# A graph kernel on one core: VectorE's step in another order, rounds in line, clears moved, and filler matmuls

## The edit

The comparisons of VectorE's step are put in another order: `onehots_s` comes first, the comparison for `ohH` stands by itself, and the four of `ohC` are spread among the other operations. VectorE's clear of the last part of `C`, so far behind the first one-hots, is cut up: the columns that held `hT` are cleared by GpSimd (partitions 64 to 127) and by a transfer on SyncE's queue (0 to 63), the rest by VectorE in two parts during the preparation. TensorE gets `keep_running`, matmuls of the identity with itself whose products nobody reads, at six places. On TensorE the ten rounds are written out, where eight of them were in a loop of four passes with two rounds each.

```diff
--- before.py
+++ after.py
@@ -157,6 +157,7 @@
         TAILF = SCOLS + 9 * 1024
         T0 = CCOLS - 2 * TAILF
         T1 = CCOLS - 2 * 4 * 2 * BATCH
+        TA = T0 + 2 * SCOLS
         EARLY = [0, 8800, 14600, 20400, T0 - 8000, T0]
         LATE = T0 - 8000
         r = Region(C[:, T0:T0 + 2 * TAILF].bitcast(F32))
@@ -213,7 +214,7 @@
         pw_loaded = [sem(f"pw_loaded{i}") for i in range(2)]
         cst_made, s_pqr, s_pq2 = [sem(f"cst_made{u}") for u in range(2)], sem("s_pqr"), sem("s_pq2")
         s_pool, scales_made = sem("s_pool"), sem("scales_made")
-        s_clear0, s_clear1, s_clears, s_dcol = sem("s_clear0"), sem("s_clear1"), sem("s_clears"), sem("s_dcol")
+        s_clear0, s_clear1, s_clears, s_clear2, s_dcol = sem("s_clear0"), sem("s_clear1"), sem("s_clears"), sem("s_clear2"), sem("s_dcol")
         s_pq1 = sem("s_pq1")
         s_b3, s_b3p = sem("s_b3"), sem("s_b3p")
         ohT_made, ohS_made = sem("ohT_made"), sem("ohS_made")
@@ -354,6 +355,7 @@
             store_table(q_tab, 0, 16, BLOCKS, s_qtab)
             sp.wait_ge(s_clear0, 1)
             sp.dma_start(sT[0:80, :], C[0:80, 0:2 * SCOLS].bitcast(F32)).then_inc(s_clears, 16)
+            sp.dma_start(C[0:64, T0:TA].bitcast(F32), C[0:64, 0:2 * SCOLS].bitcast(F32)).then_inc(s_clears, 16)
             sp.wait_ge(s_pq2, 11)
             store_table(p_tab, 1, 0, 16, s_ptab)
             sp.wait_ge(s_pq2, 14)
@@ -458,8 +460,11 @@
             for m in (ident, identb):
                 G.affine_select(out=m[:, :], in_=m[:, :], compare_op=ALU.not_equal, fill=1.0, base=0,
                                 pattern=[[-1, P]], channel_multiplier=1).then_inc(s_const, 1)
-            for n in range(2):
-                G.memset(C[:, EARLY[n]:EARLY[n + 1]].bitcast(F32), 0.0).then_inc(s_clear0, 1)
+            G.memset(C[:, EARLY[0]:EARLY[1]].bitcast(F32), 0.0).then_inc(s_clear0, 1)
+            g.wait_ge(s_clear0, 1)
+            G.memset(C[64:P, T0:TA].bitcast(F32), 0.0).then_inc(s_clear2, 1)
+            g.wait_ge(s_clear2, 1)
+            G.memset(C[:, EARLY[1]:EARLY[2]].bitcast(F32), 0.0).then_inc(s_clear0, 1)
             G.memset(C[:, EARLY[2]:EARLY[3]].bitcast(F32), 0.0).then_inc(s_clear0, 1)
             g.wait_ge(s_keyN, 1)
             step = (EARLY[4] - EARLY[3]) // 16 * 2
@@ -782,6 +787,11 @@
             link(V.tensor_tensor(b3rest[64:96], b3rest[64:96], b3p[64:96, :, :], ALU.subtract))
             V.tensor_copy(b3p[64:96, :, :], b3rest[64:96]).then_inc(s_b3p, 1)
 
+            dve.wait_ge(s_evac, COLS_AT + 2 + 7)
+            dve.wait_ge(s_gen, 32)
+            V.memset(C[:, TA:TA + 4 * 4 * BATCH].bitcast(F32), 0.0).then_inc(s_clear, 1)
+            dve.wait_ge(s_evac, FILLS.index(("key", 1)) + 1 + 7)
+            V.memset(C[:, TA + 4 * 4 * BATCH:T1].bitcast(F32), 0.0).then_inc(s_clear, 1)
             dve.wait_ge(s_evac, PRE + 7)
             dve.wait_ge(s_qtab, 32)
             dve.wait_ge(s_ptab, 32)
@@ -812,16 +822,19 @@
                 V.tensor_tensor(ohL[:, s, :, :], iota_l[:, :].unsqueeze(1).to_broadcast([P, TILES, P]),
                                 locol[:, bass.ds(i, 1), :].rearrange("p o j -> p (o j)").unsqueeze(2).to_broadcast([P, TILES, P]),
                                 ALU.is_equal)
+
+            def onehots_hi(i, s):
+
                 V.tensor_tensor(ohH[:, s, :, :], iota_l[:, 0:HI].unsqueeze(1).to_broadcast([P, TILES, HI]),
                                 hicol[:, bass.ds(i, 1), :].rearrange("p o j -> p (o j)").unsqueeze(2).to_broadcast([P, TILES, HI]),
                                 ALU.is_equal)
 
-            def onehots_c(i, s, u):
+            def onehots_c(i, s, j):
 
                 kcol = key[:, bass.ds(i, 1), :].rearrange("p o j -> p (o j)")
-                for j in (2 * u, 2 * u + 1):
-                    last = V.tensor_scalar(ohC[:, s, j, :], iota_c[:, :], kcol[:, j:j + 1], None, ALU.is_equal)
-                last.then_inc(ohC_made[u], 1)
+                made = V.tensor_scalar(ohC[:, s, j, :], iota_c[:, :], kcol[:, j:j + 1], None, ALU.is_equal)
+                if j % 2:
+                    made.then_inc(ohC_made[j // 2], 1)
 
             def node(v):
                 return nc.s_assert_within(v, 0, NODES - 1, skip_runtime_bounds_check_because=CLAMPED)
@@ -854,39 +867,43 @@
                 V.tensor_tensor(w, SEG[0:HID + 1, :], w, ALU.add).then_inc(seg_added, 1)
 
             def cleared():
-                dve.wait_ge(s_gen, 32)
-                V.memset(C[:, T0:T1].bitcast(F32), 0.0).then_inc(s_clear, 1)
-                dve.wait_ge(s_clear, 2)
+                dve.wait_ge(s_clear, 3)
                 dve.wait_ge(s_clear0, 11)
                 dve.wait_ge(s_clear1, 2)
-                dve.wait_ge(s_clears, 16)
+                dve.wait_ge(s_clears, 32)
+                dve.wait_ge(s_clear2, 1)
 
             def step(i, s, loads):
 
 
                 ahead = loads is not None
+                onehots_s(i, s)
                 if ahead:
                     onehots_p(i + 1, 1 - s, loads)
-                onehots_s(i, s)
                 if later(i, 1):
                     base = bases_for(i)
                 if later(i, 2):
                     add_sums(i - 2, base[0])
                 if ahead:
                     onehots_lo(i + 1, 1 - s)
+                    onehots_c(i + 1, 1 - s, 0)
+                    onehots_hi(i + 1, 1 - s)
+                    onehots_c(i + 1, 1 - s, 1)
                 if later(i, 1):
                     add_count(i - 1, 0, base[1])
                 if ahead:
-                    onehots_c(i + 1, 1 - s, 0)
-                    onehots_c(i + 1, 1 - s, 1)
+                    onehots_c(i + 1, 1 - s, 2)
                 if later(i, 1):
                     add_count(i - 1, 1, base[2])
+                if ahead:
+                    onehots_c(i + 1, 1 - s, 3)
 
             def edges():
                 onehots_p(0, 0, 16)
                 onehots_lo(0, 0)
-                onehots_c(0, 0, 0)
-                onehots_c(0, 0, 1)
+                onehots_hi(0, 0)
+                for j in range(TILES):
+                    onehots_c(0, 0, j)
                 cleared()
                 for i in range(3):
                     step(i, i % 2, 16 * ((i + 1) // 2 + 1))
@@ -1136,6 +1153,11 @@
 
         @block.tensor
         def _(pe):
+            def keep_running(bank, n):
+
+                for _ in range(n):
+                    T.matmul(bank, identb[:, :], identb[:, :].unsqueeze(1).to_broadcast([P, 4, P]), start=True, stop=True, skip_group_check=True)
+
             pe.wait_ge(s_const, 11)
             for f, (what, n) in enumerate(FILLS):
                 bank = banks[f % 8]
@@ -1143,6 +1165,7 @@
                     pe.wait_ge(s_evac, f - 7 if f - 8 < PQ_AT else f)
                     if FILLS[f - 8][0] == "pq":
                         pe.wait_ge(s_pqr, FILLS[f - 8][1] + 8)
+                keep_running(bank, {COLS_AT: 12, COLS_AT + 2: 2, COLS_AT + 4: 6}.get(f, 0))
                 if what == "hT":
                     pe.wait_ge(s_h, 1 if n < 3 else 2)
                     for k, b in enumerate(groups(n)):
@@ -1269,9 +1292,11 @@
                         last.then_inc(turns, 1)
 
 
+            keep_running(H1[1], 8)
             pe.wait_ge(s_clear0, 1)
             T.matmul(DEG, identb[:, :], C[:, 0:HI], start=True, stop=False, skip_group_check=True)
             general(pe, edges, edges_general)
+            keep_running(H2, 10)
             pe.wait_ge(edges_done, 1)
 
 
@@ -1297,6 +1322,7 @@
                     bank, k = (banks[6], b) if b < MB else (banks[7], b - MB)
                     last = T.matmul(bank[:, k * (FEAT + 1):(k + 1) * (FEAT + 1)], sT[0:HID + 1, b * P:(b + 1) * P], w4s[:, :], start=True, stop=True)
             last.then_inc(m_done, 1)
+            keep_running(banks[4], 16)
             pe.wait_ge(turn_a, ALONE)
             pe.wait_ge(turn_d, ALONE)
             pe.wait_ge(dmx, 1)
@@ -1333,11 +1359,8 @@
                         node_group(t, tp, n, range(0, BLOCKS), True, True).then_inc(o_done, 1)
 
             pe.wait_ge(y_set, 1)
-            iteration(0, 0)
-            with pe.Fori(0, (ITERS - 2) // 2) as m:
-                iteration(2 * m + 1, 1)
-                iteration(2 * m + 2, 0)
-            iteration(ITERS - 1, (ITERS - 1) % 2)
+            for t in range(ITERS):
+                iteration(t, t % 2)
             pe.wait_ge(flag2_set, 1)
             large = pe.value_load(flags[0:1, 1:2], min_val=0, max_val=1)
             with pe.If(large > 0):
```

## What the kernel has to compute

```python
h = maximum(_layernorm(x), 0)
# layer 1, for each edge (j = src, i = dst)
msg = concatenate([h_i, h_j - h_i])
m = relu(relu(relu(msg @ W1 + b1) @ W2 + b2) @ W3 + b3) @ W4 + b4
x = x + segment_sum(m, i) / maximum(count(i), 1)
# layer 2
h = maximum(_layernorm(x), 0)
deg = maximum(segment_sum(ones, src), 1)
w = rsqrt(deg[src] * deg[dst]); out = h
for _ in range(10):
    out = segment_sum(w * out[dst], src) * 0.9 + h * 0.1
x = x + out / gamma
```

## The kernel as it stood

| | |
|---|---|
| median of 3 runs | 1423.46 us (1417.68 to 1434.27) |
| profiled execution, its own time | 1434.14 us |
| its span | 1432.2 us |
| TensorE matmul busy | 1316.1 us (92%) |
| VectorE busy | 980.9 us (68%) |
| ScalarE busy | 630.8 us (44%) |
| GpSimd busy | 808.4 us (56%) |
| mean granted clock of TensorE | 0.96 |
| granted clock at 24 to 78 us of the span | 0.50 |
| granted clock at 84 to 1000 us | 1.00 |
| granted clock at 1056 to 1104 us | 0.50 |

### Its profile

One profiled execution on the slowest core, in us unless ns is written; L12 is line 12 of the kernel. 1 busy time (PEld: TensorE's weight loads), 2 busy tenths in 40 slices (PEclk: granted clock), 3 DMA queues, 4 the chain that ended last, 5 costly groups with the idle time before them and its releaser, 6 DMA issues.

```text
span 1432.2 us, 45037 instructions
## 1 busy us (share of the span) xinstructions
PE 1316.1 (92%) x15085; PEld 955.7 (67%) x15085; DVE 980.9 (68%) x2694; ACT 630.8 (44%) x1084; POOL 808.4 (56%) x818
## 2 busy tenths in 40 slices
PE   3699999999999999999999999999987899899998
PEld 3466555555665665556665566565567799899998
DVE  8667777777777777777776777777746846676564
ACT  5456555555555555555555555555533800000000
POOL 6667777777777777777777777777723100000000
PEclk8599999999999999999999999999975999999999
DMA  5322333333333333323333333333320000000000
GB/s 135 87 55 64 63 63 63 63 63 63 63 64 62 63 64 63 62 63 63 66 64 62 63 63 64 64 62 63 63 32 1 0 3 3 4 4 3 4 3 14
DMA packets 132361, 71.19 MB, mean 50 GB/s; under 512 B 99744, under 2 KB 118823, under 8 KB 132210
## 3 DMA queue, kind: packets, MB, share of 16 engines
q0 software_dynamic: 25088, 38.59, 13.4%
q1 hardware_dynamic: 106438, 31.02, 10.3%
q10 hardware_dynamic: 764, 0.50, 0.1%
HBM read 64.73 MB, written 4.27 MB: 48 GB/s over the span
## 4 chain that ended last, share of the span: by engine, by line
POOL 37%; PE 28%; issue 18%; DMA 8%; DVE 4%; SPq 3%; ACT 1%; POOLq 0%; DVEq 0%; ACTq 0%
POOL work L476 37%; PE psum L1316 19%; DMA work<-q_tab,idx 4%; DMA idx<-idx_d 3%; SPq L377 3%; PE psum L1287 2%; PE psum L1168 2%; PE psum L1195 1%; PE psum L1188 1%; DVE work L971 1%; PE psum L1218 1%; PE psum L1298 1%; PE psum L1209 1%; DVE C L858 0%; PE psum L1155 0%
## 5 line engine op out<-in xcount | busy, mean ns | idle before, releaser
L476 POOL DMA_INDIRECT work<-q_tab,idx x784 | 769.3, 981 | 251.2 <-issue 220.1
L1316 PE MATMUL psum<-sT,C 128*128 128x96 bf16 x6250 | 269.6, 207 | 12.8 <-DVE sT L1056 8.9
L1316 PEld LDWEIGHTS psum<-sT,C 128*128 128x128 bf16 x6250 | 268.8, 98 | 13.6 <-DVE sT L1056 9.4
L609 ACT ACTIVATE work<-psum 128x500 bf16<-128x500 f32 x392 | 230.2, 587 | 91.9 <-PE psum L1218 79.4
L823 DVE TENSOR_SCALAR work<-iota_c,key 128x500 bf16<-128x500 f16 x784 | 245.5, 374 | 0.0
L1218 PE MATMUL psum<-work 128*128 128x500 bf16 x784 | 241.3, 375 | 0.0
L1195 PE MATMUL psum<-work,w2s 64*128 64x512 f32 x392 | 223.8, 651 | 0.0
L1168 PE MATMUL psum<-identb,work 128*64 128x128 bf16 x2352 | 170.6, 223 | 45.9 <-DMA work<-q_tab,idx 42.1
L1209 PEld LDWEIGHTS psum<-work 128*65 128x65 f32 x1568 | 108.9, 140 | 150.7 <-issue 150.1
L1168 PEld LDWEIGHTS psum<-identb,work 128*64 128x64 bf16 x2352 | 140.6, 111 | 94.3 <-DMA work<-q_tab,idx 94.0
L1188 PE MATMUL psum<-w3s,work 128*128 128x64 f32 x1568 | 199.9, 271 | 0.0
(11 more groups left out here) (150 smaller groups left out, 1000.7 us busy)
## 6 DMA issues: line engine op xcount, KB each, us to landing
work<-rel_d SPq DMA_DIRECT2D x196, 96.0 KB
work<-q_tab,idx POOLq DMA_INDIRECT x784
work<-p_tab SPq DMA_DIRECT2D x392, 12.0 KB
idx<-idx_d SPq DMA_DIRECT2D x196, 2.0 KB
sT<-C SPq DMA_DIRECT2D x1, 1000.0 KB, 9.5
q_tab<-work SPq DMA_DIRECT2D x1, 768.0 KB, 4.9
p_tab<-work SPq DMA_DIRECT2D x1, 768.0 KB, 8.9
q_tab<-work SPq DMA_DIRECT2D x1, 432.0 KB, 5.0
```

What stands on the lines that cost most here:

```text
L476: G.indirect_dma_start(out=gat[:, q, j, :, :].rearrange("p k f -> p (k f)"), out_offset=None, in_=q_tab, in_offset=bass.IndirectOffsetOnAx ...
L609: A.activation(cst[:, u, :], CP[u][:, 0:PCOLS], ACT.Copy).then_inc(cst_made[u], 1)
L1316: last = T.matmul(banks[n][:, o:o + 3 * FEAT], C[:, b * PITCH + m * P:b * PITCH + (m + 1) * P], y3[tp][:, b, :, :].rearrange("p k f -> p ( ...
```

## A guess before measuring

GpSimd's gathers were taken to pace the batches at about 5.1 us. Start 9, turning 2, rounds 11 and reordered step 1 summed to 23 us gained, 1423.5 to 1400 us, range 1380 to 1419.

## Timing with the edit

Change in run time: -0.82%.

| | before | after |
|---|---|---|
| median | 1423.12 us (8 runs, 1417.68 to 1434.27) | 1411.22 us (8 runs, 1408.23 to 1415.27) |
| ratio to before | | 0.9918, 95% interval 0.9894 to 0.9943 |
| profiled execution, its span | 1432.2 us | 1407.7 us |
| mean granted clock | 0.960 | 0.982 |

The kernel became 0.8% faster, 11.7 us by the ratio (0.0082 of 1423), where 23 us were forecast.

A forecast was written before the change was run, and what follows sets the result against it.

The forecast's parts named there:

- The rounds: TensorE's ten rounds: gaps at the three jumps back read as the jump; written in line, about 11 us go.
- The start: Before and in the first batches: 7 - 3.5 + 5, about 9 us gained.
- 7 us for VectorE's clear: Start: the 7.0 us clear ending just before batch 1 moves into VectorE's waits for a transfer and leaves the path.
- 5 for TensorE's earlier high clock: Batches 1 to 3: fillers and earlier start bring 2.4 GHz some batches sooner, up to 3.5 us each; 5 taken.
- 3.5 for the new transfer: Start: the 0.8 MB clearing transfer ahead of the p_tab stores takes back an estimated 3 to 4 us.
- The fillers: Start and turning: fillers help bring 2.4 GHz sooner; ten at clock 0.50 may hold up the first turn by 2 us.
- the turning: Turning of the matrix, between batches and rounds: first turn maybe 2 us later, later turns gain; 2 us gained.
- The reorder: VectorE's step in the batches: work moves inside its slack, sum unchanged, GpSimd perhaps less disturbed; 1 us gained.
- The feared 0.2 us a batch: Rival: reorder lengthens each of 196 batches by 0.2 us, costing 39 us, time 1439 us; slower given 0.05.

## Review

### Why the prediction was right on the rounds and wrong on the start

**The rounds, right.** The forecast read gaps of 2.9 and 1.1 us at each of three jumps back in TensorE's loop as the cost of the jump, 11 us in all. That holds, and it is the main cause of the measured gain. With only the rounds written out, the kernel before took 1412.5 us, 0.9937 of before (0.9915 to 0.9959), and with all of the change but the rounds it took 1421.0 us, 0.9986 of before. So the jumps are worth about 9 to 10 of 12 us. In the three profiles with the loop TensorE stood 9.4 to 11.0 us without a matmul in the rounds; its matmuls there took 269.4 to 269.6 us in sum, in line 265.8 to 267.9, in part because after five of the nine gaps the granted clock was 0.50 for some us. The profile named VectorE's last step as what ended the gap, since its end and the first matmul lay 0.05 us apart at the first jump. At the other two they lay 0.03 and 0.31 us apart, in a kernel with the loop put back a matmul started 0.04 us before that step ended, and with the rounds in line TensorE worked on through the same 2.8 us of VectorE's work.

What TensorE waits for can be read from the queue that carries instructions, in transfers of 16 KB. In each of the nine gaps one starts, 0.2 to 0.7 us after the last matmul. The kernels with the loop had 59 to 62 such transfers in the whole span, those in line 55 or 56, so the loop's body was not kept from one pass to the next. In the batches TensorE also runs in a loop, of four batches a pass, with 328 matmuls and weight loads: there was no such transfer from 95 to 1040 us in any profile, and no gap over 0.9 us between 100 and 1030 us. So it is not the jump by itself that costs, but the jump back over a body that has to be loaded again. The Trainium skill's page "Advanced Engine Details and Errata", section "ISA Cache", gives TensorE 128 KB of instruction cache in lines of 16 KB and 256 instructions; the estimate from that page is 2048 instructions, and a pass of two rounds has 2500 (1250 matmuls and their weight loads). By that rule the start of the loop is no longer there after a jump back. The traces agree: the pass of 2500 is loaded again, with 2.8 to 3.3 us without a matmul at each jump, and the pass of 328 is not. The size at which this begins they do not show.

**The start, wrong: the failed step.** The forecast added 7 us for VectorE's clear and 5 for TensorE's earlier high clock, took off 3.5 for the new transfer, and had 9 us. All that the change holds beside the rounds is worth 2 us (0.9986, 0.9963 to 1.0009), where 12 had been forecast. The step that failed is the pricing: the forecast had itself said that GpSimd's gathers set the pace, and then it priced what TensorE gains. The kernel after ended its batches at 1049.5 us, and the three profiles of kernels with before's start at 1055.6, 1052.3 and 1049.5. The 5 us for an earlier high clock were not there reliably either: in the first profile of after the clock rose at 56.3 us and batch 3 came at 67.9 (75.2 and 78.6 in two profiles of before), but with only the rounds put back into their loop, and so with the same start, the clock rose at 69.4 us and batch 3 came at 73.9. The gathers moved the same way in every profile: with the new transfer in its place the first one of batch 2 started at 52.1 to 55.8 us, where with before's start it was 47.6 to 48.3. The new 0.8 MB transfer stood ahead of the two `p_tab` stores, which landed in 12.9 to 13.6 us in place of 8.9 to 9.4, and the first loads, the index loads among them, were 5.7 us late, where 3.5 had been taken off. With that transfer behind the stores the gather started at 50.05 us and the kernel took 1403.75 us, 0.9873 of before; the first loads were then 2.1 us late. So the transfer's place cost 3.6 us there, as forecast, and it was not all: the fillers, for which the forecast had no cost in the start, put off the `q_tab` stores by 2 us and the first gather by 1.5 to 2.3 us. The Trainium skill's page "DMA: Bandwidth & Descriptors", section "Queues, rings and completion order", says that each DMA engine consumes the descriptors of a ring in order; the later landing of the stores and its part recovery when the transfer moved agree with it.

**The fillers, no gain.** The forecast counted on them for the clock in the start and for 2 us in the turning. Without any filler the kernel took 1410.1 us, with them 1411.2. In the start they did not bring the high clock sooner in a way that repeats: it came at 59.6 us without them, and at 56.3, 66.8, 69.4 and 71.1 us in four profiles with them. Between last batch and rounds it was 85.5 us without and 85.0 with them. In this execution with them TensorE had dropped to 1.2 GHz before the ten fillers ahead of the turning, and they took 4.03 us; in three other kernels with fillers it was still at 2.4 GHz, they took 2.16 us, and the turning was 79.9 to 82.2 us. If there is a gain in the turning, it is within the noise of these times.

**The reorder, not told apart from nothing.** The forecast gave it 1 us. With the old order the kernel took 1409.1 us (0.9898, 0.9875 to 0.9921), no longer than with the new one (0.9918, 0.9894 to 0.9943), and a batch was 5.103 us against 5.107. The feared 0.2 us a batch did not come.

**The size.** The median came out 11 us above the forecast of 1400 us, mostly by the term of the start. It lies inside the stated range of 1380 to 1419, at 0.8% faster; the forecast had given 0.77 to a gain of over 1% and 0.18 to a change within 1%. The first two profiles alone would have misled the other way: they show 24.5 us, close to the 23 forecast, of which 11.2 us is the distance between two profiles of the unchanged kernel.

**Open.** Why the kernel with the moved transfer gained 6.4 us when its batches ended 1.2 us sooner is not shown in full. Its turning ran at 2.4 GHz where that of the kernel after began at 1.2 GHz, but two kernels with the transfer in its first place had the high clock there too. Nor is it shown why 2.1 us of the first loads' delay remain with the transfer moved; the fillers are the first candidate, as without them the loads came at 47.2 us and with them at 48.2, 48.5 and 50.8.

### What to carry to other kernels

Price a start by the engine that sets the pace behind it: here that engine was GpSimd, held by index loads, and a lead of TensorE of 7 to 11 us at batch 3 was 2 to 5 us at batch 20, and in another execution of the same start there was hardly any lead. Before a difference in a start is read from two profiles, take a second profile of one of the kernels. When a clear is turned into a transfer, look at what stands behind it in its queue. When the engine named as the releaser has no dependency in the code on the work that waits, distrust the name, look whether the wait recurs at every jump of a long loop, and compare the page's count of instruction transfers.

### What the runs showed of the hardware

- A jump back over a loop of 1250 matmuls on TensorE, three in each of three profiles, left it without a matmul for 2.8 to 3.3 us, in some passes with a second gap of 0.5 to 1.1 us 47 matmuls later. The same rounds in line, 6250 matmuls in 267.42 us, had no gap; of five kernels in line, one had a gap of 0.9 us and one of 0.2 us.
- In each of the nine gaps at these jumps a transfer of 16 KB on the queue of instructions started 0.2 to 0.7 us after the last matmul. In line there was one for about 255 matmuls and weight loads, every 5.4 us, and TensorE did not stop for it. A loop of 328 matmuls and weight loads had none in 945 us.
- After five of the nine gaps the granted clock was 0.50 for some us; 1250 matmuls then took 54.7 to 54.8 us in place of 53.3.
- With one transfer of 800 KB within SBUF ahead of two stores in the same queue, these landed in 13.6 and 12.9 us; with it behind them in 10.1 and 10.5 us; without it in 8.9 and 9.4 us.
- One and the same kernel took its clock steps at other moments in other executions: the rise after the start at 78.5 and 71.0 us, the fall at the end of the batches at 1054.7 and 1060.9 us. The spans were 1432.2 and 1421.0 us.
